# Neighbour counts from a row of the running-count products, through DRAM to a column

**Profiler page.** One profiled execution on the slowest core, in us unless ns is written; L12 is line 12 of the kernel. 1 busy time (PEld: TensorE's weight loads), 2 busy tenths in 40 slices (PEclk: granted clock), 3 DMA queues, 4 the chain that ended last, 5 costly groups with the idle time before them and its releaser, 6 DMA issues.

```text
span 1443.6 us, 31812 instructions
## 1 busy us (share of the span) xinstructions
PE 1363.1 (94%) x13438; PEld 908.4 (63%) x13438; DVE 1124.1 (78%) x1949; ACT 729.0 (51%) x660; POOL 15.5 (1%) x30
## 2 busy tenths in 40 slices
PE   6988988899999999999999999899999999999996
PEld 4455666344444444444444444359999999999996
DVE  6676777997453334897777777689999999999996
ACT  5666878222100000222011111498999999999960
POOL 1010000000000000000000000000000000000000
PEclk9999999999999999999999999999999999999998
DMA  7768887564430101222132233654034042240210
GB/s 226 254 188 241 244 230 184 128 151 126 108 123 29 29 25 41 45 51 51 59 88 73 80 102 102 196 181 120 22 82 102 2 101 45 59 101 22 43 41 21
DMA packets 208935, 148.58 MB, mean 103 GB/s; under 512 B 174842, under 2 KB 179176, under 8 KB 204198
## 3 DMA queue, kind: packets, MB, share of 16 engines
q1 hardware_dynamic: 208826, 146.99, 37.5%
HBM read 89.67 MB, written 31.96 MB: 84 GB/s over the span
## 4 chain that ended last, share of the span: by engine, by line
PE 78%; DVE 11%; DMA 4%; issue 4%; ACT 2%; SPq 1%; POOL 0%; DVEq 0%; POOLq 0%; ACTq 0%
PE PS L1616 28%; PE PS L644 25%; PE PS L553 16%; PE PS L673 2%; DVE rows L1330 2%; PE PS L1489 2%; DMA arena<-arena 2%; PE PS L1570 1%; PE PS L1552 1%; PE PS L1574 1%; ACT small L1017 1%; DVE arena L1412 1%; DVE arena L374 1%; DMA rows<-in_adj 1%; DMA wh_rows<-rows 0%
## 5 line engine op out<-in xcount | busy, mean ns | idle before, releaser
L1616 PE MATMUL PS<-arena,rows 128*128 128x130 f16 x7744 | 448.5, 221 | 15.2 <-DVE rows L1330 15.0
L1616 PEld LDWEIGHTS PS<-arena,rows 128*128 128x128 fp8e5 x7744 | 446.9, 98 | 17.0 <-DVE rows L1330 16.4
L1083 ACT ACTIVATE rows<-arena,small 128x2708 int8<-128x2708 f32 x176 | 432.3, 2538 | 11.7 <-DMA arena<-f_rows 7.3
L644 PE MATMUL PS<-rows,arena 128*128 128x512 f16 x1806 | 394.7, 380 | 7.2 <-DVE rows L400 3.4
L644 PEld LDWEIGHTS PS<-rows,arena 128*128 128x128 bf16 x1806 | 175.6, 98 | 218.3 <-DVE rows L400 3.9
L553 PE MATMUL PS<-arena 128*128 128x512 f16 x1320 | 291.6, 381 | 4.7 <-DMA arena<-arena 4.7
L553 PEld LDWEIGHTS PS<-arena 128*128 128x128 f16 x1320 | 128.5, 98 | 158.6 <-issue 9.2
L452 ACT ACTIVATE small<-small 128x1 f32<-128x1 f32 x88 | 17.6, 200 | 346.9 <-DVE small L349 346.8
L1330 DVE SCALAR_TENSOR_TENSOR rows<-rows,small,neigh_code 128x677 int32<-128x677 int32 x176 | 154.3, 919 | 3.4 <-PE PS L1616 2.5
L566 DVE TENSOR_SCALAR arena<-neigh_code 128x2816 bf16 (+1 forms) x44 | 71.2, 1618 | 104.6 <-PE PS L644 104.5
L1333 DVE SCALAR_TENSOR_TENSOR rows<-rows,neigh_code 128x677 int32<-128x677 int32 x176 | 139.8, 858 | 1.9 <-PE PS L1616 1.9
(11 more groups left out here) (173 smaller groups left out, 1063.5 us busy)
## 6 DMA issues: line engine op xcount, KB each, us to landing
rows<-in_adj SPq DMA_DIRECT2D x21, 1354.0 KB, 6.9
arena<-f_rows SPq DMA_DIRECT2D x8, 1408.0 KB, 9.7
self_rows<-arena SPq DMA_DIRECT2D x22, 256.0 KB, 3.1
arena<-self_rows SPq DMA_DIRECT2D x22, 256.0 KB, 2.6
x_rows<-rows SPq DMA_DIRECT2D x22, 256.0 KB, 2.0
h_rows<-arena SPq DMA_DIRECT2D x22, 256.0 KB, 2.0
arena<-h_rows SPq DMA_DIRECT2D x22, 256.0 KB, 3.0
arena<-x_rows SPq DMA_DIRECT2D x8, 704.0 KB, 8.0
```

The source lines that it names most:

```text
L644: ins = pe.matmul(PS[:, 6 + s, :], blk[:, s, j, :], Y[:, j, part, :], start=j == 0 and part == 0, stop=j == NT - 1)
L1083: act.activation(signs[:, s % SRING, 0:N], frow[h % 2][:, 0:N], ACT.Sign, bias=nf2[:, h, j:j + 1], scale=-1.0).then_inc(S("l_sign"), 1)
L1616: ins = pe.matmul(PS[:, b, c:c + 2 * OC], near8[:, unit(h, part, j) % RING, i * P:(i + 1) * P], piece[:, j].rearrange("p s c -> p (s c)"), ...
```

**Timings so far.**

| | kernel before |
|---|---|
| time, median of 3 runs | 1446.39 us |
| profiled execution, time | 1445.35 us |
| profiled execution, span | 1443.6 us |
| PE busy | 1363.1 us (94%) |
| VectorE (DVE) busy | 1124.1 us (78%) |
| ScalarE (ACT) busy | 729.0 us (51%) |
| mean granted clock of TensorE | 0.983 |
| chain that ended last | PE 78%, DVE 11%, DMA 4%, issue 4%, ACT 2% |

**Task.**

```python
# layer 0
s = adj_f @ h[:, 0];  s = where(sum(adj, 1) > 0, s, 0)
x = x + relu(h @ w_self.T + s[:, None] * sum(w_neigh, 1)[None, :])
# layer 1
mask = (adj > 0); deg = sum(mask, 1)
agg = mask @ h / maximum(deg, 1)
x = x + relu(concat(h @ W_self + b_self, agg @ W_nb + b_nb) @ W_comb + b_comb)
# layer 2
keep = Ab & (cumsum(Ab, 1) <= 64); cnt = keep.sum(1)
nb_mean = keep @ h / maximum(cnt, 1)
x = x + leaky_relu(h @ W_line.T + b_line) + where(cnt > 0, leaky_relu(nb_mean @ W_nb.T + b_nb), 0)
# layer 3: eight attention heads of 64 columns over the same adj
```

**Patch.** The 22 one-column products of each tile are gone. The running-count product of `tile_counts` holds the whole count of each node in one of its rows (partition 32, `LONE`): VectorE copies this row of 128 numbers out of PSUM, and a DMA stores it as one row of `deg_dram`, for each tile. After the last tile the 22 x 128 numbers are read back twice: as 22 rows, from which the row of nodes without neighbours is made, and element by element as a 128 x 22 column form (`deg`). The inverses are made from it in the projection of layer 1, before the results of tile 17, and not ahead of that projection. A transposition on TensorE, and the copy of its result on ScalarE, are gone too.

```diff
+        deg_dram = nc.dram_tensor("deg_dram", [NT, P], f32).ap()
...
+                if l == 1 and isinstance(t, int) and t == NT - 5:
+                    between()
                 dve.wait_ge(S("p_mm"), b0 + t + 1)
...
+            def store_degrees(t):
+                sp.wait_ge(S("b_deg"), t + 1)
+                sp.dma_start(deg_dram[t:t + 1, :], deg_row[LONE:LONE + 1, t % 2, :]).then_inc(S(f"deg_out{t % 2}"), 16)
             load_adj(3)
+            store_degrees(0)
             turn_masks(2)
...
                 turn_masks(t)
                 if t + 3 < NT:
                     load_adj(t + 3)
+                store_degrees(t - 2)
...
+            store_degrees(NT - 2)
+            store_degrees(NT - 1)
+            sp.wait_ge(S("b_code"), 3 * NT)
+            sp.dma_start(V[COPY:COPY + TAIL, NT - 1, :], V[0:TAIL, NT - 1, :]).then_inc(S("iso_in"), 16)
+            pipeline(sp, [(6, load_x1), (-1, store_own), (2, turn_h1)], period=4, begin=2, until=4)
+            for s in range(2):
+                sp.wait_ge(S(f"deg_out{s}"), 16 * (NT // 2))
+            sp.dma_start(deg_rows[0:NT, :], deg_dram[:, :]).then_inc(S("deg_in"), 16)
+            with nc.allow_non_contiguous_dma(reason="degrees as a column"):
+                sp.dma_start(deg[:, :], deg_dram.rearrange("t p -> p t")).then_inc(S("deg_in"), 16)
+            pipeline(sp, [(6, load_x1), (-1, store_own), (2, turn_h1)], period=4, begin=4, until=NT - 2)
             sp.wait_ge(S("iso_row"), 1)
...
-            act.wait_ge(S("iso_ps"), 1)
-            act.activation(iso_row[0:NT, :], PS[0:NT, 7, 0:P], ACT.Copy, scale=3.0).then_inc(S("iso_row"), 1)
...
                 dve.tensor_scalar_min(carry[:, s, :], PS[:, 6 + s, 0:P], KEEP + 1.0).then_inc(S("b_carry"), 1)
+                if t >= 2:
+                    dve.wait_ge(S(f"deg_out{s}"), 16 * (t // 2))
+                dve.tensor_copy(deg_row[LONE:LONE + 1, s, :], PS[LONE:LONE + 1, 6 + s, 0:P]).then_inc(S("b_deg"), 1)
...
-            link(dve.tensor_copy(deg[:, :].rearrange("p (a s) -> p s a", s=2), PS[:, 6:8, P:P + HALF]))
-            link(dve.tensor_scalar(has[:, :], deg[:, :], 0.0, None, ALU.is_gt))
-            link(dve.tensor_scalar(iso[:, :], has[:, :], -1.0, 1.0, ALU.mult, ALU.add))
...
+            def degrees():
+                dve.wait_ge(S("deg_in"), 32)
+                dve.tensor_scalar(iso_row[0:NT, :], deg_rows[0:NT, :], 0.0, 3.0, ALU.is_equal, ALU.mult).then_inc(S("iso_row"), 1)
+                link(dve.tensor_scalar(has[:, :], deg[:, :], 0.0, None, ALU.is_gt))
...
-            project_dve(dve, 1)
+            project_dve(dve, 1, between=degrees)
...
                 if t >= 2:
                     pe.wait_ge(S("b_carry"), t - 1)
+                    pe.wait_ge(S("b_deg"), t - 1)
                 for j in range(NT):
-                    pe.matmul(PS[:, 6 + s, 0:P], before[:, NT - 1 - j:NT - 1 - j + P], edge[:, t % 3, j % HALF, :, j // HALF],
+                    ins = pe.matmul(PS[:, 6 + s, 0:P], before[:, NT - 1 - j:NT - 1 - j + P], edge[:, t % 3, j % HALF, :, j // HALF],
                               start=j == 0, stop=j == NT - 1)
-                for j in range(NT):
-                    ins = pe.matmul(PS[:, 6 + s, P + t // 2:P + t // 2 + 1], edge[:, t % 3, j % HALF, :, j // HALF],
-                                    before[:, NT:NT + 1], start=j == 0, stop=j == NT - 1)
                 ins.then_inc(S("b_count"), 1)
...
-            pe.wait_ge(S("iso"), 1)
-            pe.transpose(PS[0:NT, 7, 0:P], iso[:, :], ident_f[:, :]).then_inc(S("iso_ps"), 1)
```

More of the change, by code:

```diff
@@ L122, in gnn_program @@
         Z = sb("arena", [P, 14080], f32)
-        SMALL = sb("small", [P, 512], f32)
+        SMALL = sb("small", [P, 768], f32)
         def carve(region, byte, shape, dt):
@@ L202, in gnn_program @@
         fw32 = carve(SMALL, 1780, [KT, 2 * H], f32)
+        deg_row = carve(SMALL, 2048, [2, P], f32)
+        deg_rows = carve(Z, 47104, [P], f32)
         s_col = carve(SMALL, 0, [NT], f32)
@@ L209, in gnn_program @@
         has = carve(SMALL, 440, [NT], f32)
-        iso = carve(SMALL, 528, [NT], f32)
         h0col = carve(SMALL, 616, [NT], f32)
@@ L307, in signed, with project_dve @@
             return NT * h + j + 1
-        def project_dve(dve, l, part="all"):
+        def project_dve(dve, l, part="all", between=None):
             b0 = NT * l
@@ L815, in _ @@
               .then_inc(S("iso_in"), 16)
-            sp.wait_ge(S("b_code"), 3 * NT)
-            sp.dma_start(V[COPY:COPY + TAIL, NT - 1, :], V[0:TAIL, NT - 1, :]).then_inc(S("iso_in"), 16)
-            pipeline(sp, [(6, load_x1), (-1, store_own), (2, turn_h1)], period=4, begin=2, until=NT + 1)
+            pipeline(sp, [(6, load_x1), (-1, store_own), (2, turn_h1)], period=4, begin=NT - 2, until=NT + 1)
             def copy_low(l):
@@ L1210, in _ @@
             project_dve(dve, 1, "first statistics")
-            dve.wait_ge(S("b_count"), NT)
-            link(dve.tensor_copy(deg[:, :].rearrange("p (a s) -> p s a", s=2), PS[:, 6:8, P:P + HALF]))
-            link(dve.tensor_scalar(has[:, :], deg[:, :], 0.0, None, ALU.is_gt))
-            link(dve.tensor_scalar(iso[:, :], has[:, :], -1.0, 1.0, ALU.mult, ALU.add))
-            dve.sem_inc(S("iso"), 1)
-            project_dve(dve, 1, "first normalised")
[L1218 to L1222, removed]
+            project_dve(dve, 1, "first normalised")
+            def degrees():
+                dve.wait_ge(S("deg_in"), 32)
+                dve.tensor_scalar(iso_row[0:NT, :], deg_rows[0:NT, :], 0.0, 3.0, ALU.is_equal, ALU.mult).then_inc(S("iso_row"), 1)
+                link(dve.tensor_scalar(has[:, :], deg[:, :], 0.0, None, ALU.is_gt))
+                link(dve.tensor_scalar(rdeg[:, :], deg[:, :], 1.0, Y_SCALE, ALU.max, ALU.mult))
+                link(dve.reciprocal(rdeg[:, :], rdeg[:, :]))
+                link(dve.tensor_scalar(rcnt[:, :], deg[:, :], float(KEEP), 1.0, ALU.min, ALU.max))
+                link(dve.tensor_scalar(rcnt[:, :], rcnt[:, :], Y_SCALE, None, ALU.mult))
+                link(dve.reciprocal(rcnt[:, :], rcnt[:, :]))
             project_dve(dve, 1, "first low")
-            project_dve(dve, 1)
+            project_dve(dve, 1, between=degrees)
             def weight_terms(a):
```

**Predicted.** TensorE was taken to pace the counting tiles with weight products, DMA and ScalarE the later ones. The sum -6.4 + 1 + 0.5 + 1.5 = -3.4 us gave 1443 us, 1435 to 1450 in 8 of 10 cases.

**Effect.** Change in run time: -0.41%.

The kernel after takes 1439.24 us in the median of 20 runs (1435.83 to 1444.22), the kernel before 1446.30 us in the median of 20 runs (1440.16 to 1449.73) that were taken beside it. The ratio is 0.9959, 95% interval [0.9949, 0.9969]: 0.0041 x 1446.3 = 5.9 us less, with 4.5 to 7.4 us as the bounds. The ratio takes all runs together; the two medians by themselves lie 7.1 us apart, inside these bounds.

What follows compares the result with a forecast made beforehand.

Steps and rivals of the forecast that it cites:

- main term: Counting stage: removing the one-column products, 0.53 us in 12 of 22 tiles of the chain of waits, saves 6.4 us.
- the tiles behind them: Counting tiles after those with weight products: DMA and ScalarE set the pace, DMA share 0.97, TensorE busy 21.2 of 27 us.
- the 22 stores: Counting stage: 512-byte stores queued ahead of the mask transposes cost some tenths each where DMA sets the pace, 1 us in all.
- closer loads: Counting stage: with DMA share already 0.88, a faster TensorE pulls the loads closer together, costing 0.5 us.
- a stall of TensorE behind the column read: Layer 1's projection: the 2816-element read takes 8 to 10 us in the transposes' queue, stalling about 1.5 us.
- the rival story: Layer 1's projection: read takes some 20 us, TensorE stands 12 us, restarts at lower clock; near 1455 us; over 0.5% slower: 0.16.
- the assumed slack: Layer 1's projection: the column read has about one tile, some 5 us, plus 2 us before the next transpose must land.
- the inverses only move: Inverses of the counts, on VectorE: they only move, with no term of their own in the sum.

**Why the prediction was right in its main term and too cautious in the sum.**

- **Which engine sets the pace, and by how much: right where the weight products stand, and in part lucky in the total.** The forecast took the one-column products to cost 0.53 us in each of 12 of 22 tiles, since TensorE paced the tiles that carry weight products, and their removal to be worth 6.4 us. The main cause of the measured gain of 5.9 us (ratio 0.9959 [0.9949, 0.9969]) is this time of TensorE: with 21 of the 22 products left out of the old kernel and nothing else changed, the ratio is 0.9964; with the 22 products put back into the new kernel it is 1.0002. The distance between 1.0002 and 0.9959 is 0.0043 x 1444.1 = 6.2 us, with some 2 us either way (estimated from the two intervals). In the traces the period of a tile with weight products is 7.88 us before, 7.33 after, 7.36 with 21 of 22 left out, and 7.88 with all put back. An earlier carry on VectorE, which came with the removal, is not the cause: with all products in the new kernel TensorE waits for no other engine from 160 to 200 us. But of the 12 places in the chain of waits only nine lie in the tiles that carry weight products, 9 x 0.53 = 4.8 us, and there the stage up to the 13th carry is 4.9 us longer with the products put back (96.5 us, not 91.7). The other three, 1.6 us of the forecast, lie in later tiles, for which the forecast itself named DMA and ScalarE as the pace.
- **That the tiles behind them give next to nothing: neither shown nor excluded.** The forecast gave nothing for the tiles through which the chain of waits does not pass. From the 13th carry to the last it is 50.2 us before and 49.0 after, 50.3 with the products put back, and 50.8 without them but with four row buffers in place of two. As two kernels without the products differ by 1.8 us here (49.0 and 50.8), the 1.6 us of those three tiles cannot be told from the scatter.
- **What the new route costs: this is the step that failed.** The forecast added 1 us for the 22 stores, 0.5 us for closer loads and 1.5 us for a stall of TensorE behind the column read, 3.0 us in all, and so came to 3.4 us of gain where 5.9 were measured. With the products put back into the new kernel, so that the route stands by itself, it costs 0.3 us (-1.4 to +1.9), where stores and stall alone were to cost 2.5. The 0.5 us for closer loads cannot show in that run, as its pace is the old one, and no run measures it by itself.
- **In it, the stall behind the column read did not come.** The forecast gave this read of 2816 elements 8 to 10 us and TensorE 1.5 us of standing still, and in the rival story 12 us of it. In the trace after, TensorE multiplies without a gap from 257.85 to the end of the projection at 366.8 us while the read is issued at 275.50. Only the queue's issue may show it: the load behind it needs 1.71 us to issue, not 0.58. The trace holds no landing time for the read, so how much of the assumed slack it used is not known.
- **The stores do hold up VectorE, at no cost to the end.** In the last nine tiles VectorE waits 5.3 us for stores, two of which land 6.0 and 8.7 us after their issue behind loads of `adj`, and the chain of waits passes through these two. With four row buffers in place of two this wait is gone and the ratio is 0.9963, not lower than 0.9959: VectorE then waits 3.7 us for transposed masks and 3.2 us for TensorE. The old kernel with 21 of the 22 products left out, which has no such store, waits 5.9 us for transposed masks there. So another wait stood behind the one that was taken away.
- **The degree work ahead of the projection was worth nothing by its move**, as the forecast had it with "the inverses only move": from the last carry to the projection's first product it is 7.8 us before and 8.1 after. VectorE is done sooner and waits 1.4 us for ScalarE instead.

**What to carry to other kernels.**

A group of small products on the pacing engine is worth its time in the chain of waits times the tiles in which that engine sets the pace: here 0.53 us in nine tiles for certain, a measured gain of some 6 us in all, not the 15 us (22 x 0.69 us of busy time) that the busy column has for it. A place in the chain of waits is not yet a tile in which the engine sets the pace: three of the 12 places lay in tiles paced by others. A detour through DRAM for a few kilobytes, with its read issued 70 us ahead of its first use, cost nothing measurable beside it (0.3 us, -1.4 to +1.9), even where its stores wait behind large loads. And a step in the chain of waits is only worth removing if no other wait stands just behind it; an added buffer is the cheap way to find out.

**What the runs showed of the hardware that had not been expected.**

A product of one column, with a weight load of its own of 128 x 128, costs 0.53 us / 22 = 24 ns in the chain of waits, while a product of 128 columns costs 1.23 / 22 = 56 ns: a column count of 1 in place of 128 saves little more than half. The Trainium skill, page "TensorE: Matmul & The Clock Gate", section "Back-to-back issue gap", puts the floor for 1 to 64 columns at about 25 ns; the trace agrees with its 24 ns.

A store of 512 bytes, issued 0.4 to 0.7 us behind a load of 1354 KB in the same queue, reported its landing only after 6.0 and 8.7 us; such a load itself takes 6.5 us to land in the median. No trace here shows the landing of such a store without a load ahead, so that the load is the reason is not shown. Two buffers for such a row are needed again after 10.4 us where VectorE paces the tiles (5.20 us a tile), and that was not always enough: a copy at 192.50 us was stored by 204.72, 12.2 us later, 5.9 of them ahead of the issue of the store. VectorE waited three times in the last nine tiles, 2.4 us at the longest.
